# A selective scan over channels: state rows by broadcasting DMA, joined multiplies, and the next unit's steps in another order

## Time and profile before

| | us |
|---|---|
| time, median of 3 runs (lowest, highest) | 2147.54 (2145.48, 2150.41) |
| time of the profiled execution | 2156.62 |
| its span | 2154.8 |
| VectorE busy in the span | 1030.2 |
| TensorE busy in the span | 1646.6 |
| scan of the layer: first and last VectorE scan start | 973.1 and 1313.0 |
| VectorE busy from 1062 to 1152, one unit of 90 us | 83.52 |
| TensorE busy in the same stretch, at granted clock 0.85 | 72.37 |

### The profile page before, as it was taken

How to read it: one execution, slowest core, us unless ns; L and a number is a source line. 1 busy time by engine, 2 the same in 40 slices (tenths; PEclk the granted TensorE clock), 3 DMA queues, 4 the chain that set the end, 5 groups by cost and what they waited for, 6 DMA issues and landing times.

```text
span 2154.8 us, 22401 instructions
## 1 busy us (share of the span) xinstructions
PE 1646.6 (76%) x6418; PEld 1087.1 (50%) x6419; DVE 1030.2 (48%) x1962; ACT 695.4 (32%) x1208; POOL 328.1 (15%) x384
## 2 busy tenths in 40 slices
PE   5877548999995877757787767499559965775894
PEld 2555445766772545333344334266537752364782
DVE  3233352222224555328998996554453343345552
ACT  2233322333333454323334342232313223022441
POOL 0000002222211000000000000165024410003660
PEclk8877559999996899967888888699579987876997
DMA  8000051110002000300000002322611130202223
GB/s 279 1 0 0 0 195 32 35 34 34 30 24 81 0 0 1 117 0 1 0 0 0 0 0 108 109 88 76 238 35 64 64 107 9 44 3 87 88 82 127
DMA packets 82021, 118.25 MB, mean 55 GB/s; under 512 B 21613, under 2 KB 69422, under 8 KB 80814
## 3 DMA queue, kind: packets, MB, share of 16 engines
q1 hardware_dynamic: 64654, 73.84, 10.2%
q0 software_dynamic: 15744, 43.01, 6.1%
q10 hardware_dynamic: 1568, 0.71, 0.1%
HBM read 82.89 MB, written 34.64 MB: 55 GB/s over the span
## 4 chain that ended last, share of the span: by engine, by line
PE 60%; DVE 20%; ACT 7%; DVEq 4%; issue 4%; DMA 3%; SPq 1%; ACTq 1%; POOL 0%; POOLq 0%
PE PS L842 13%; PE PS L863 11%; DVE W L2107 6%; PE PS L851 4%; PE PS L463 3%; DVE W L2101 3%; PE PS L838 3%; PE PS L203 2%; PE PS L504 2%; PE PS L792 2%; PE PS L1300 2%; DVEq L2105 2%; PE PS L861 2%; PE PS L824 2%; DMA W<-rows_y 2%
## 5 line engine op out<-in xcount | busy, mean ns | idle before, releaser
L755 POOL DMA_INDIRECT S<-rows_x,SOURCE x164 | 158.9, 969 | 1325.7 <-DVE SOURCE L1028 1257.8
L842 PE MATMUL PS<-W,S 128*128 x624 | 294.0, 604 | 6.4 <-DVE S L1033 3.6
L863 PE MATMUL PS<-W,S 128*128 x1092 | 255.0, 380 | 0.5 <-DVE S L1058 0.4
L1033 DVE COPY S<-PS 128x256 f32<-128x256 f32 x164 | 69.6, 424 | 316.4 <-PE PS L824 316.4
L759 POOL DMA_INDIRECT rows_y<-S,TARGET x164 | 161.2, 983 | 379.9 <-DVE S L1056 226.8
L863 PEld LDWEIGHTS PS<-W,S 128*128 128x128 f32 x1092 | 198.6, 190 | 23.3 <-issue 1.1
L842 PEld LDWEIGHTS PS<-W,S 128*128 128x128 f32 x624 | 119.8, 193 | 110.7 <-issue 105.2
L1987 PE MATMUL PS<-W,WS 128*128 128x512 f32 x256 | 150.4, 742 | 8.7 <-DVE W L2111 8.7
L1136 ACT ACTIVATE S<-PS 128x512 f32<-128x512 f32 (+1 forms) x125 | 66.3, 530 | 280.6 <-PE PS L842 197.1
L2107 DVE TENSOR_TENSOR_SCAN W<-W 128x2048 f32<-128x2048 f32 x32 | 141.6, 4424 | 2.4
L1132 ACT ACTIVATE S<-PS,WS 128x128 f32<-128x128 f32 x312 | 84.7, 382 | 86.3 <-PE PS L851 86.0
(11 more groups left out here) (416 smaller groups left out, 2524.2 us busy)
## 6 DMA issues: line engine op xcount, KB each, us to landing
W<-in_w SPq DMA_DIRECT2D x2, 8192.0 KB, 25.5
W<-rows_y SPq DMA_DIRECT2D x32, 512.0 KB, 7.4
W<-in_w SPq DMA_DIRECT2D x4, 4096.0 KB, 12.9
rows_x<-S SPq DMA_DIRECT2D x16, 512.0 KB, 6.6
W<-in_w SPq DMA_DIRECT2D x2, 2048.0 KB, 19.2
S<-rows_x,SOURCE POOLq DMA_INDIRECT x164, 2.7
rows_y<-S,TARGET POOLq DMA_INDIRECT x164, 2.4
gram<-W SPq DMA_DIRECT2D x16, 162.0 KB, 2.0
```

What stands on the lines that cost most here:

```text
L755: pool.indirect_dma_start(xc[j % DEPTH], None, k.dram["rows_x"], bass.IndirectOffsetOnAxis(k.SOURCE[:, j:j + 1], 0)).then_inc(xc_loaded[j ...
L842: mm = nc.tensor.matmul(up_bank(s)[:, b * 512:(b + 1) * 512], xct[:, ct, :], w1[:, ct, bass.ds(e, 1), b * 512:(b + 1) * 512], start=ct == ...
L863: mm = nc.tensor.matmul(out[:, 0:CH], ht[s][:, f, :], w2[:, bass.ds(e, 1), f, :], start=f == 0, stop=f == inner - 1)
```

```diff
-            for n in range(g * group, (g + 1) * group):
-                dve.wait_ge(b_done, u * states + (n + 1))
-                V.tensor_tensor(h[:, :, n % group, :], du, spread(b_bank(n), 1, CT), ALU.mult).then_inc(b_used, 1)
+            slot_free(dve, u, g)
+            b_in(dve, u, g)
+            V.tensor_tensor(h, spread(du, 2, group), spread(b_row(u, g), 1, CT), ALU.mult).then_inc(b_used, 1)
...
-            for n in range(g * group, (g + 1) * group):
-                dve.wait_ge(c_done, u * states + (n + 1))
-                V.tensor_tensor(h[:, :, n % group, :], h[:, :, n % group, :], spread(c_bank(n), 1, CT), ALU.mult).then_inc(c_used, 1)
-            if g == 0 and not first:
+            c_in(dve, u, g)
+            V.tensor_tensor(h, h, spread(c_row(u, g), 1, CT), ALU.mult).then_inc(c_used, 1)
+            if g == 1 and u:
                 add_back(dve, u - 1)
-            if front:
-                dve_front[g](dve, u + 1)
+            if u + 1 < UNITS:
+                if g == 2:
+                    find_buckets(dve, u + 1)
+                elif g == 3:
+                    find_rank(dve, u + 1)
+                    find_order(dve, u + 1)
+                elif g == groups - 1:
+                    finish_delta(dve, u + 1)
...
+    def sync(sp):
+        for u in range(UNITS):
+            sp.wait_ge(rows_ready, u + 1)
+            source = rows[u * 2 * states:(u + 1) * 2 * states]
+            sp.dma_start(source, sorted_rows[64:96]).then_inc(rows_stored, 16)
+            sp.wait_ge(rows_stored, 16 * (u + 1))
+            for g in range(groups):
+                i = u * groups + g
+                first = u * 2 * states + g * group
+                if i >= 3:
+                    sp.wait_ge(b_used, i - 2)
+                sp.dma_start(b_rows[i % 3], spread(rows[first:first + group], 0, P)).then_inc(b_loaded[i % 3], 16)
+                if i >= 2:
+                    sp.wait_ge(c_used, i - 1)
+                sp.dma_start(c_rows[i % 2], spread(rows[first + states:first + states + group], 0, P)).then_inc(c_loaded[i % 2], 16)
...
     def count(pe, v):
         pe.wait_ge(own_ready, v + 1)
+        out = bank(5)[:, 0:TT * buckets]
+        nc.tensor.matmul(out, k.ones, ahead.rearrange("p t n -> p (t n)"), start=True, stop=False)
+        nc.tensor.matmul(out, k.ltri, own, start=False, stop=True).then_inc(count_ready, 1)
+
+    def sort_rows(pe, v):
+        pe.wait_ge(perm_ready, v + 1)
+        pe.wait_ge(scores_ready, 2 * v + 2)
         for b in range(PAIR):
             for it in range(IT):
                 tt = b * IT + it
-                ahead = bank(7)[:, tt * buckets:(tt + 1) * buckets]
-                terms = [(k.ones, above[:, b * IT + j, :]) for j in range(IT)]
-                terms += [(k.ones, own[:, b * IT + j, :]) for j in range(it)] + [(k.ltri, own[:, tt, :])]
-                for n, (left, right) in enumerate(terms):
-                    mm = nc.tensor.matmul(ahead, left, right, start=n == 0, stop=n == len(terms) - 1)
-        mm.then_inc(count_ready, 1)
+                mm = nc.tensor.matmul(bank(4)[:, b * PIX:(b + 1) * PIX], table[:, tt, :], perm[:, tt, :], start=tt == 0, stop=False, skip_group_check=True)
+        mm.then_inc(rows_psum, 1)
+
+    def add_prompts(pe, v):
+        pe.wait_ge(own_sorted, v + 1)
+        nc.tensor.matmul(bank(4), prompts, sorted_own, start=False, stop=True, skip_group_check=True).then_inc(prompt_ready, 1)
...
-    def split_projections(dve, v):
-        dve.wait_ge(xd_psum, v + 1)
-        nc.vector.tensor_copy(xd, bank(7)[96:P, :]).then_inc(xd_ready, 1)
-        k.split(dve, parts[:, k.unit_of(v)], rest, bank(7)[0:96, :]).then_inc(parts_ready, 1)
...
+        for u in range(UNITS):
+            skip(pe, u)
+            if u:
+                turn_back(pe, u - 1)
+                pe_back(pe, u - 1)
+            turn_perm(pe, u)
+            for g in range(groups):
+                if u + 1 < UNITS:
+                    if g == 1:
+                        turn_tokens(pe, u + 1)
+                        score(pe, u + 1)
+                    elif g == 3:
+                        count(pe, u + 1)
+                    elif g == 4:
+                        sort_rows(pe, u + 1)
+                        sort_tokens(pe, u + 1)
+                        add_prompts(pe, u + 1)
+                    elif g == 5:
+                        project_dt(pe, u + 1)
+                add_up(pe, u, g)
...
             op.then_inc(decay_ready.sem, 1)
+            if g == 1 and u:
+                act.wait_ge(summed, u * groups)
+                A(ys.rearrange("p t c -> p (t c)"), two_banks(0), ACT.Copy).then_inc(ys_ready.sem, 1)
                 act_back(act, u - 1)
```

More of the change, by code:

```diff
@@ L1846, in layer_scan_channels @@
     groups = states // group
+    n_cols = buckets + 2 * states + 32
     scratch = Carver(k.W, 12288, 32768)
-    means_n = scratch.take(CT, buckets)
+    columns = scratch.take(CT, n_cols)
     mean_sq = scratch.take(CH, rows=buckets)
@@ L1857, in layer_scan_channels @@
     idx = scratch.take(TT, 8)
-    own = scratch.take(TT, buckets)
     above = scratch.take(TT, buckets)
+    ahead = scratch.take(TT, buckets)
     prod = scratch.take(TT, buckets)
@@ L1865, in layer_scan_channels @@
     xs = scratch.take(CT, UNIT)
[L1866 to L1871, removed]
+    table = scratch.take(TT, P)
+    own = table[:, :, 0:buckets]
+    sorted_rows = scratch.take(UNIT)
+    sorted_own = scratch.take(UNIT, rows=buckets)
     delta = scratch.take(CT, UNIT)
@@ L1875, in layer_scan_channels @@
     h_all = [scratch.take(CT, group, UNIT) for _ in range(2)]
+    flat_b2 = k.b2.rearrange("p e n -> p (e n)")
+    b_rows = [scratch.take(group, UNIT) for _ in range(3)]
+    c_rows = [flat_b2[:, i * group * UNIT:(i + 1) * group * UNIT].rearrange("p (s n) -> p s n", s=group) for i in range(2)]
+    z = k.SQ[1]
+    raw = xt.rearrange("p t c -> p (t c)").rearrange("p (t n) -> p t n", t=CT)
     ys = k.SQ[0]
     yt = xt
-    ssq_ready, means_ready, mt_psum = (
-        sem(f"l3_{n}") for n in ("ssq_ready", "means_ready", "mt_psum"))
@@ L1897, in nothing @@
-    def nothing(eng, v):
-        pass
+    rows = nc.dram_tensor("rows_bc", (UNITS * 2 * states, UNIT), F32, kind="Internal").ap()
+    root_ready, neg_a_ready = (Count(k, n, 1) for n in ("root_ready", "neg_a_ready"))
+    permt_psum, prep_ready = (Count(k, n, raises) for n, raises in (("permt_psum", UNITS), ("prep_ready", 2)))
+    xt_psum, xt_ready, soft_ready, xs_psum, ys_ready, yt_psum, yt_ready, back_ready = (
+        Count(k, n, UNITS) for n in ("xt_psum", "xt_ready", "soft_ready", "xs_psum", "ys_ready", "yt_psum", "yt_ready", "back_ready"))
@@ new lines, in layer_scan_channels @@
+    vector_step, tensor_step, decay_ready = Count(k, "vector_step", 2), Count(k, "tensor_step", 1), Count(k, "decay_ready", UNITS * groups)
+    scores_psum, scores_ready, own_ready, count_ready, rank_ready, perm_ready, rows_psum, rows_ready, rows_stored = (
+        sem(f"l3_{n}") for n in ("scores_psum", "scores_ready", "own_ready", "count_ready", "rank_ready", "perm_ready", "rows_psum", "rows_ready", "rows_stored"))
+    z_psum, delta_ready, own_sorted, prompt_ready, permt_ready, scanned, summed = (
+        sem(f"l3_{n}") for n in ("z_psum", "delta_ready", "own_sorted", "prompt_ready", "permt_ready", "scanned", "summed"))
@@ new lines, in layer_scan_channels, with two_banks, nth_group, b_in @@
+    b_loaded = [sem(f"l3_b_loaded{i}") for i in range(3)]
+    c_loaded = [sem(f"l3_c_loaded{i}") for i in range(2)]
+    b_used, c_used = (sem(f"l3_{n}") for n in ("b_used", "c_used"))
+    def two_banks(first):
+        return k.PS[:, first:first + 2, :].rearrange("p a b -> p (a b)")
+    def nth_group(u, g):
+        return u * groups + g + 1
+    def b_in(eng, u, g):
+        i = u * groups + g
+        eng.wait_ge(b_loaded[i % 3], 16 * (i // 3 + 1))
+    def c_in(eng, u, g):
+        i = u * groups + g
+        eng.wait_ge(c_loaded[i % 2], 16 * (i // 2 + 1))
@@ L1932, in sort_tokens, with project_dt, turn_perm, turn_back @@
                     tt = b * IT + it
-                    mm = nc.tensor.matmul(bank(6 + ct)[:, b * PIX:(b + 1) * PIX], xt[:, tt, ct * P:(ct + 1) * P], perm[:, tt, :], start=it == 0, stop=it == IT - 1)
+                    mm = nc.tensor.matmul(bank(2 + ct)[:, b * PIX:(b + 1) * PIX], xt[:, tt, ct * P:(ct + 1) * P], perm[:, tt, :], start=it == 0, stop=it == IT - 1)
         mm.then_inc(xs_psum.sem, 1)
-    def sort_buckets(pe, v):
-        pe.wait_ge(xs_ready.sem, xs_ready(v + 1))
+    def project_dt(pe, v):
+        pe.wait_ge(rows_ready, v + 1)
+        for ct in range(CT):
+            mm = nc.tensor.matmul(bank(2 + ct), k.dtw[:, ct * P:(ct + 1) * P], sorted_rows[96:P], start=True, stop=True)
+        mm.then_inc(z_psum, 1)
+    def turn_perm(pe, u):
+        pe.wait_ge(soft_ready.sem, soft_ready(u + 1))
         for b in range(PAIR):
             for it in range(IT):
[L1940 to L1959, removed]
```

(176 more changed lines are left out.)

189 lines of the change are left out of this document (75 added, 114 removed).

## The result

| | before | after |
|---|---|---|
| time, median (lowest, highest), us | 2146.65 (2145.48, 2150.41), 4 runs | 2095.26 (2093.26, 2097.70), 4 runs |
| profiled execution, its span, us | 2156.62, 2154.8 | 2097.15, 2095.3 |
| the layer: end of the layer ahead to its last add to x, us | 890.80 to 1330.77: 439.97 | 879.44 to 1266.79: 387.35 |
| of it, up to the first scan over a group | 82.27 | 61.73 |
| first to last scan over a group | 339.88 | 305.04 |

The ratio after to before is 0.9764, with a 95% interval of 0.9745 to 0.9784. The medians of the launch differ by 51.4 us. The traced pair differs by 59.5 us: the layer lost 52.6 us and starts 11.4 us earlier, and the rest behind it takes 4.5 us more.

A forecast was written before the change was run, and what follows sets the result against it. The prediction took VectorE to set the pace in the scan over channels. Gains of 1 + 16.5 + 2 + 16 = 35.5 us took 2147.5 us to 2112 us, range 2092 to 2130 us.

The forecast's parts named there:

- up to the first scan: Serial stretch ahead of the first scan: shorter count, one product for buckets and projection, no splitting, earlier start; 16 us gained.
- VectorE sets the pace: In the scan over channels VectorE goes multiply to scan to multiply almost without a gap, about 9.2 us per group.
- splitting, three units: Splitting of the projections leaves VectorE's path in each unit prepared during a scan: 4.5 us in three units.
- copy of the buckets, three units: Bucket copy leaves VectorE's path in each unit prepared during a scan: 0.67 us in three units.
- copy of the scores and waits for them, less the small adds: On VectorE, per unit prepared during a scan: about 0.8 us goes, two small adds cost 0.4 us back.
- joined multiplies: In VectorE's scans, two multiplies of 1024 become one of 2048: perhaps 1 us gained in all.
- decay waits: At a unit's start VectorE's 2.39 us wait for the decay goes in three units; ScalarE no longer copies sums first.
- new waits of the third group: First group's sum stands behind a long TensorE list: estimated 1.7 us of new waiting before the third group.
- the relief of TensorE, the strongest rival: Over the scans, TensorE's relief gave the time by prompt scores and sums: 10 us or more; no chance given.
- No wait for the loads: Rows of each group, two loads of 512 KB, asked for a group or more ahead: no wait expected.
- The feared 2290 us: A group's two loads run one after the other, 14.8 us instead of 9.2 us, 32 times; slower had chance 0.07.

## Why the prediction was right, and what it sized wrongly

The kernel became 51.4 us faster, 2146.65 to 2095.26 us, where the prediction had 35.5 us and 2112 us with a range of 2092 to 2130 us. The direction and what sets the pace were right; the gain was half as large again as forecast, and the time lies in the lower part of the range. The main cause: VectorE sets the pace of this layer, and its path got shorter, at the start and between the scans. Over the scans VectorE's busy time fell from 315.6 to 297.5 us, and its idle time by nearly as much, from 24.4 to 7.5 us. The layer's stretch went from 439.97 to 387.35 us, 52.6 us. The measured column divides this by the starts of VectorE's instructions in the two traces.

| part of the layer | predicted gain, us | measured, us |
|---|---|---|
| up to the first scan | 16 | 20.5 |
| splitting, three units | 13.5 | 13.7 |
| copy of the buckets, three units | 2.0 | 1.8 |
| copy of the scores and waits for them, less the small adds | 1.2 | 7.1 |
| joined multiplies | 1 | 3.8 |
| decay waits | 7 | 7.2 |
| new waits of the third group | -5 | 0 |
| rest of the scans, waits for the first spread row most of it | 0 | 1.2 |
| tail | 0 | -2.8 |

**VectorE sets the pace.** Right. It is busy 297.5 of the 305 us of the scans. With bfloat16 products as many as had spread the rows put back on TensorE as pure load, the scans took 305.06 us against 305.04; so the relief of TensorE, the strongest rival, gave nothing by itself.

**The splitting is on the path.** Right, 4.5 to 4.6 us in each of three units. With five of its seven instructions taken out of the kernel before, 12.3 us less of work on VectorE's path in four units, the layer was 10.9 us shorter; 1.4 us came back as waits.

**"about 0.8 us of copying and awaiting the scores."** This step, the work and waiting around the next unit's scores, failed: 0.4 us a unit with the small adds taken off, where the traces give 7.1 us in three units. The prediction had the wait of one unit, 0.68 us. In the other two VectorE waited 3.77 and 2.12 us. Timeline of the kernel before, in its first and third unit:

```profile
992.94 0.19 DVE L2043 COPY W<-PS 128x32 f32<-128x32 f32 x1 [3.77 <-PE PS L1912]
...
1175.04 0.19 DVE L2043 COPY W<-PS 128x32 f32<-128x32 f32 x1 [2.12 <-PE PS L1912]
```

After, all such waits are gone, and ScalarE makes the copy. VectorE now asks for the scores a group later, while TensorE makes them, as before, between the sums of the first and the second group. That the later asking is the reason was not tested by itself. It fits a run in which TensorE summed each group ahead of its steps for the next unit: though the scores came later there, VectorE waited for them in one unit alone, 0.84 us. That run's scans took 42.8 us longer, for the count and the decays came late; the kernel before did not have that order, so this is no part of the gain.

**"joining them gives perhaps 1 us in all."** Mis-sized. With the multiplies taken apart again, on the same loaded rows, the scans were 4.6 us longer, 4.6 / 62 = 0.07 us for each pair between the first and the last scan. The prediction had 2.35 us, the length of an overlapped pair, and no length for the joined instruction. The distance from one start to the next shows it: 2.31 us for a pair up to the memset, 2.25 us joined. The Trainium skill, VectorE: DVE Perf Modes, in the section on the TRN2 errata, says that a single large tile pays the latency once and gives (N + 151) / 0.96 ns for an fp32 add of two tensors. The lengths of the multiplies here agree (1224 and 2291 ns by that page, medians of 1214 to 1224 and of 2285 to 2293 ns in the traces). The 0.16 us per pair that follows from it as an estimate does not show: the gain was 0.07 us, for the two instructions of a pair overlap (2.35 us together, where twice 1.22 us would be 2.44 us).

**The decay wait goes, a wait of the third group comes.** Half right. The waits for the decay at the start of a unit, 2.39, 2.06 and 2.33 us, went. With ScalarE's copy of the sums put back to the unit's end, waits of 3.86, 4.14 and 4.14 us returned and the scans grew by 12.3 us, so that copy is the cause; its price in the new kernel is larger than 2.39 us. The 1.7 us of new waiting per unit, an estimate for which the prediction showed no row, did not come. In the trace after, the first group's sums ended before they were needed:

```profile
1031.04 3.60 PE L2028 MATMUL PS<-W,WS 128*128 128x512 f32 x8
...
1037.43 2.29 DVE L2131 TENSOR_TENSOR W<-W 128x2048 f32<-128x2048 f32 x1
```

The sums end at 1034.64 and the third group's multiply starts at 1037.43 without a wait.

**Ahead of the first scan, 16 us.** The mechanism was right and the size was low by 4.5 us. The start up to the first turning of tokens gave 5.4 us (5 forecast), the count 4.6 (5), sorting and projecting up to delta 7.3 (6). The rest, 3.2 us, was not in the sum: 1.9 us from the delta product on, which ran 1.98 us at a granted clock of 0.97 instead of 3.75 us at 0.50 (its higher and its lower level), and 1.4 us in turning the tokens and making the scores. With the 28 products of the count put back alone, this stretch grew by 4.6 us and the scans did not.

**No wait for the loads.** Right. Loads of 512 KB landed in 4.1 and 5.0 us against groups of 9.11 us, and not one multiply waited for them. The feared 2290 us needed 7.4 us each, one after the other; in the trace the two loads of a group are issued 0.4 us apart (948.01 and 948.38 us), so they overlap.

**What the prediction left out: the tail.** From the start of the last scan to the end of the layer the time grew by 2.8 us, 20.58 instead of 17.82 us. The last sums took 5.40 us where they had taken 3.70 us, and started only when the joined multiply had ended, 6.86 us behind the start of the last scan instead of 5.80 us. TensorE had a granted clock of 0.78 in the 40 us that end with the last multiply, where it had 0.87 before. What lowered it isn't shown: with extra products on TensorE as load its last sums took 5.99 us and the tail 21.17 us.

```profile
1280.00:1320.00 40.00, 24.06 (x49) 9.60 (x50) 39.06 (x27) 7.68 (x12) 0.00 (x0) 0.87 0.00 0
```

```profile
1213.00:1253.00 40.00, 23.90 (x35) 8.75 (x33) 39.23 (x18) 7.68 (x12) 0.00 (x0) 0.78 0.19 66
```

Open: the rest of the launch behind the layer is 4.5 us longer (824.0 and 828.5 us). It goes with the kernel, for it recurs in the traced variants of the new kernel (827.1 to 829.0 us), and the kernel before with less splitting has 824.5 us. Some 3 us of it fall in one stretch where the granted clock was 0.82 in both traces of the old code (1800 to 1862 us in the kernel before) and 0.78 in the new kernel (1738 to 1803 us). What lowered the clock there isn't shown.

## What to carry to other kernels

Before a step of one engine is priced, read its wait in every unit and not in one: three units had 3.77, 0.68 and 2.12 us. Where an engine takes its work in program order, put the short steps that another engine will ask for ahead of the long one that must wait for data, and copies of finished results behind the first work of the next round; here the opposite of the first cost 42.8 us and the opposite of the second 12.3 us. Work moved off an engine with slack gains nothing by itself (0.02 us of the scans here for 30.8 us of products); it pays where it takes work or waits from the engine that sets the pace, as the splitting did.

## What the runs showed of the hardware that was not expected

More load on TensorE raised its granted clock. Over the scans it was 0.81 in the changed kernel and 0.87 with the extra products. Without them TensorE sat idle 1.7 to 10.5 us before most groups' sums, which then ran in 5.1 to 6.6 us (once, behind 1.80 us, in 3.70 us), at the lower of its levels (1.2 GHz) for a part (granted clock 0.61 from 966.0 to 972.4 us); straight behind other products they took 3.6 to 3.7 us, at the higher one (2.4 GHz; granted clock 1.00 from 1031 to 1035 us). In the kernel before the sums took 3.6 to 6.3 us too, the longer ones straight behind other products, so this does not hold as a rule. Nothing waited for them after except at the tail.

The launch time moves with the clock in a layer that the change doesn't touch. In the convolution layer ahead, the same 256 products had a median length of 401 ns in one trace and 277 ns in the other, the line being 504 before and 505 after; the granted clock was 0.69 from 93 to 267 us before and 0.73 from 93 to 255 us after:

```profile
L504 PE MATMUL PS<-W x256: 192/401/403, 93.1 to 266.5; 128*128 128x32 f32 x128
```

```profile
L505 PE MATMUL PS<-W x256: 192/277/403, 92.9 to 255.0; 128*128 128x32 f32 x128
```

The scan layer then started at 890.80 and at 879.44. That this is not the change shows in the kernel before with less splitting, whose code ahead of the layer is the same as before: 277 ns, and a start at 881.05. Across the traces of the new kernel and its variants that start lay between 875.93 and 894.32 us, while the time to the first scan agreed within 0.06 us wherever its code was the same.
